# A transformer layer on eight cores: the weighted values of the visit before move behind the group's matmuls

## The edit

In each visit the call that issues the weighted values of the visit before moves from behind the scores to the end of the visit, behind the denominators, the unit for the bound, the group of projections and the part of the output projection. No other line changes.

```diff
@@ tensor(t), the loop over the visits
                 elif s == 1 and j == 11:
                     kb.then_inc(t_s2, 1)
-            if V:
-                weighted(V - 1)
             if j == 2 and V > 12:
                 denominators(V // 12 - 1)
             u = unit_in(V)
...
             if V in OUTS:
                 out_part(*OUTS[V])
+
+            if V:
+                weighted(V - 1)
         t.wait_ge(s_xb, NVIS)
         weighted(NVIS - 1)
```

## The program it belongs to

```python
x = x + attn(layernorm(x))            # x: (2, 4096, 2048), f32
x = x + ffn(layernorm(x))

def attn(x):
    q, k, v = heads(x @ Wq + bq), heads(x @ Wk + bk), heads(x @ Wv + bv)   # d=32 heads, h=64 wide
    scores = einsum('bdsh,bdth->bdst', q, k) / sqrt(32)
    weights = softmax(scores, axis=-1)
    feats = einsum('bdst,bdth->bdsh', weights, v)
    return merge(feats) @ Wo + bo

def ffn(x):                            # qlinear: x @ ((wq - 128) * scale).T
    return qlinear(silu(qlinear(x, wq_gate)) * qlinear(x, wq_up), wq_down)
```

## Where the time went without the edit

| | |
|---|---|
| time, three runs | 2827.03, 3025.44, 3296.51 us (median 3025.44) |
| the profiled execution | 2829.37 us, span of the slowest core 2827.8 us |
| spans of the eight cores | 2809.8 to 2827.8 us, granted clock 0.975 to 0.980 |
| TensorE matmuls busy (PE) | 2662.2 us, 94% |
| VectorE busy (DVE) | 1951.4 us, 69% |
| ScalarE busy (ACT) | 1805.5 us, 64% |
| GpSimd busy (POOL) | 461.1 us, 16% |

### Profiler output for the unedited kernel

One profiled execution on the slowest core, in us unless ns is written; L12 is line 12 of the kernel. 1 busy time (PEld: TensorE's weight loads), 2 busy tenths in 40 slices (PEclk: granted clock), 3 DMA queues, 4 the chain that ended last, 5 costly groups with the idle time before them and its releaser, 6 DMA issues.

```text
span 2827.8 us, 41948 instructions; the slowest of 8 cores (2809.8 to 2827.8 us)
## 1 busy us (share of the span) xinstructions
PE 2662.2 (94%) x14016; PEld 1065.6 (38%) x14016; DVE 1951.4 (69%) x1935; ACT 1805.5 (64%) x1938; POOL 461.1 (16%) x421
## 2 busy tenths in 40 slices
PE   4889999999999999999999995778999999999998
PEld 3533333333333333333333331224444444444443
DVE  5847877887887888788787786866766767631111
ACT  4637777778777777777777774445666655544420
POOL 3621111120120111111111112303000000001100
PEclk9989999999999999999999996889999999999999
DMA  8913213222311321222321217323555555578840
GB/s 249 277 21 42 38 25 40 41 26 36 47 30 28 45 36 27 44 34 25 44 36 25 42 23 201 97 71 113 87 89 90 89 84 83 88 149 159 145 113 30
DMA packets 128864, 210.16 MB, mean 74 GB/s; under 512 B 78480, under 2 KB 88208, under 8 KB 121616
## 3 DMA queue, kind: packets, MB, share of 16 engines
q0 software_dynamic: 28512, 104.87, 23.9%
q1 hardware_dynamic: 100144, 102.61, 14.8%
HBM read 272.70 MB, written 29.11 MB: 107 GB/s over the span
## 4 chain that ended last, share of the span: by engine, by line
PE 78%; ACT 6%; DVE 5%; DMA 4%; issue 4%; POOL 1%; SPq 1%; DVEq 0%; ACTq 0%; POOLq 0%
PE PSA L559 30%; PE PSA L755 18%; PE PSA L810 10%; PE PSA L672 7%; PE PSA L614 7%; DVE acc L1152 3%; ACT ptB L910 2%; ACT ptA L910 2%; PE PSA L730 2%; PE PSA L641 1%; DMA normD<-nmax 1%; DMA xst<-xb 1%; PE PSA L624 1%; ACT ptA L920 1%; DMA nbc<-normD 1%
## 5 line engine op out<-in xcount | busy, mean ns | idle before, releaser
L1152 DVE TENSOR_TENSOR acc<-acc,ptA 128x1536 f32<-128x1536 f32 (+1 forms) x352 | 587.0, 1667 | 268.1 <-ACT ptA L920 188.0
L1152 DVE TENSOR_TENSOR acc<-acc,ptB 128x1536 f32<-128x1536 f32 (+1 forms) x352 | 601.4, 1709 | 0.1
L920 ACT ACTIVATE ptA<-PSA,biasP 128x1536 bf16<-128x1536 f32 (+1 forms) x320 | 437.9, 1369 | 152.5 <-PE PSA L672 139.7
L559 PE MATMUL PSA<-lnxT,wvb 128*128 128x512 bf16 x2048 | 477.0, 380 | 0.0
L559 PE MATMUL PSA<-lnxT,wkb 128*128 128x512 bf16 x1920 | 450.2, 383 | 2.2 <-ACT lnxT L836 2.2
L920 ACT ACTIVATE ptB<-PSA,biasP 128x1536 bf16<-128x1536 f32 (+1 forms) x320 | 436.8, 1365 | 0.0
L672 PE MATMUL PSA<-qc,kc 64*128 64x512 bf16 x1024 | 299.8, 383 | 50.9 <-ACT ptB L920 27.9
L810 PE MATMUL PSA<-wdb,gu 128*128 128x512 bf16 x1408 | 305.1, 379 | 1.3 <-DVE gu L1197 0.8
L674 PE MATMUL PSA<-qc,kc 64*128 64x512 bf16 x1024 | 301.8, 386 | 0.0
L614 PE MATMUL PSA<-ptA,vc 128*64 128x512 bf16 x1024 | 298.8, 395 | 1.5 <-ACT ptB L910 1.5
L616 PE MATMUL PSA<-ptB,vc 128*64 128x512 bf16 x1024 | 298.9, 395 | 0.0
(11 more groups left out here) (112 smaller groups left out, 2916.5 us busy)
## 6 DMA issues: line engine op xcount, KB each, us to landing
xst<-xb SPq DMA_DIRECT2D x32, 1024.0 KB, 6.9
wr<-wg POOLq DMA_DIRECT2D x44, 512.0 KB, 8.0
wr<-wu POOLq DMA_DIRECT2D x44, 512.0 KB, 7.1
wdb<-wd POOLq DMA_DIRECT2D x44, 512.0 KB, 6.3
wvb<-wv POOLq DMA_DIRECT2D x16, 512.0 KB, 6.3
wqb<-wq POOLq DMA_DIRECT2D x16, 512.0 KB, 6.1
woD<-wo POOLq DMA_DIRECT2D x16, 512.0 KB, 10.0
res<-xb SPq DMA_DIRECT2D x8, 1024.0 KB, 12.7
```

The costliest lines, as they stand in the source:

```text
L559: i = t.matmul(bkf(bank), w[:, m * 128:(m + 1) * 128], lnx[:, 4 * tg:4 * tg + 4, m * 128:(m + 1) * 128], start=(m == 0), stop=(m == 15))
L920: s.activation(out=pt[V % 2][:, 0:w], in_=PSA[:, bank * 512:bank * 512 + w], func=AF.Exp, bias=biasP[p % 2][:, half:half + 1], scale=1.0). ...
L1152: v.tensor_tensor(out=dst, in0=dst, in1=src, op=ALU.add).then_inc(v_sm, 1)
```

## Timing with the edit

Slower: a run takes 1.9% more time than it did.

The changed kernel takes 2882.2 us (median of four executions, lowest 2880.53 us) against 2827.03 us for the fastest time before. The ratio of the new time to the old is 1.0192, with a 95% interval from 1.0162 to 1.0222: it is slower by some 54 us, and whether by more than 2% stays open. All ratios leave out the executions that a lower granted clock of one or both dies made clearly longer, and where the profile itself was of such an execution (the change in two visits alone, with one die near 0.89 and the other at 0.98), it is read on the other die.

A forecast was written before the change was run, and what follows sets the result against it. TensorE was taken to set the pace in the 384 attention visits. From the lowest time, 2827.03 us, a quarter of a 12 us ceiling, 3 us, was taken off, with no seam cost: 2824 us, range 2785 to 3030 us.

The forecast's parts named there:

- a gain of 3 us: TensorE's waits for exponentials (6.0 us) and maxima (3.1 us), scaled by 32/24: ceiling 12 us, a quarter of it expected.
- the upper end of the range: Whole kernel: 3030 us, leaving room for the spread of the three times of before, 2827 to 3297 us.
- the visits were read as a cycle: 384 attention visits: weighted values move ahead of scores, scores still follow the previous visit's exponentials, probability buffers still free in time.
- what it does to the exponentials: ScalarE in each visit: projection eviction, about 0.7 us, runs under weighted values and scores, so exponentials need not wait behind it.
- 84 us for dearer seams: Two new seams per visit, each 0.11 us dearer over 384 visits: about 2911 us; slower by over 2%, chance 0.07.
- TensorE sets the pace: 384 attention visits: a visit of three blocks runs without a hole on TensorE, taking some 5.08 us.
- the eviction moved 0.77 us ahead against the exponentials: ScalarE in each visit: the projection bank is finished some 0.77 us earlier against the exponentials.

## Afterwards

### Why the prediction was wrong

The forecast was a gain of 3 us, to 2824 us; some 54 us were lost. The measured 2882 us lies inside the stated range of 2785 to 3030 us, but by luck: the upper end of the range was set by the spread of the times of before, and no step of the forecast led there.

1. The main cause, shown: all projection groups accumulate in one PSUM bank, and a group may not start before ScalarE has evicted the one before it. The change uncovered this eviction at two places of each pass, visits 0 and 1, and there TensorE waits 0.77 us and 0.83 us, 46 us in 58 waits; with 14 short ones in visit 9 of a pair's second pass it is 49.0 us over the whole span, where the kernel before had no such wait. With the weighted values back in their old place in these two visits alone the ratio to the kernel before is 1.0005 (0.9969 to 1.0041) and the waits come to 2.9 us; with the change in these two visits alone TensorE waits 46.3 to 47.9 us for the eviction, and the lowest time is 2880.34 us.

2. The step that failed: the visits were read as a cycle, "group, scores, weighted" that becomes "group, weighted, scores", in which the same work lies between two groups. That is so in the plain visits that hold one group, and there a visit of three blocks takes 5.08 us in both kernels. But visit 0 holds the end of one group and the start of the next. The cycle was not drawn there, though the calls show it: the share of four matmuls closes the one group between the scores, and the next group is issued behind them in the same visit. Before, the weighted values lay between; after, one block of scores does.

3. The second half of the same error: the eviction was looked at only for what it does to the exponentials, and its other customer was left out. TensorE's wait for the bank at the start of a group did not show among the waits of the trace before, because other work covered all but 0.07 us of it in visit 0. From the rows: in the changed kernel the eviction starts 0.15 us behind the end of the last matmul that the trace models (1249.41 to 1249.56), takes 0.69 us, and the next group starts 0.24 us behind it, 1.08 us in all. Before, one block of scores and the weighted values, with the changes of tile shape between them, took about 1.0 us from the end of the share (1215.73 to 1216.74, counting 0.31 us from the start of the last weighted matmul at 1216.43), and the group began 0.07 us later. After, the block of scores covers 0.24 us, and 0.8 us show.

4. The copy of bank 6 was also left out. It stands ahead of the eviction in ScalarE's order of visit 1. Before, its weighted values had long been there, and it ran right behind the exponentials (at 1219.31); now they come at the end of visit 0, the copy waits 1.92 us for them, and the eviction behind it waits too. With the two exchanged in the changed kernel the wait of visit 1 vanished and the time fell to 2861.88 us, ratio to the kernel before 1.0111 (1.0063 to 1.016). With the weighted values back in their old place in visit 0 alone, 0.34 us of wait stayed in visit 1, where the scores alone lay between two groups, and the ratio was 1.0044 (1.0012 to 1.0075). The Trainium skill ("PSUM — Partial Sum Buffer", Engine vs sequencer instructions) says that ScalarE's queue is strictly first in, first out; the trace agrees: the eviction's bank was complete about 1.4 us before it started at 1255.51.

5. The way to a slower kernel that the prediction named, 84 us for dearer seams (a seam is the time that TensorE loses where one tile shape follows another), was not it. From group to weighted values the sixteen matmuls at 0.216 us leave about 0.11 us, and the two seams behind them 0.1 us each (0.31 us from start to start, where 0.21 to 0.22 us is the step), as in the order before.

6. What was right: TensorE sets the pace, the eviction moved 0.77 us ahead against the exponentials and stopped holding them up, and that was worth little. TensorE's idle time ahead of the scores fell by 2.2 us as a mean of the eight cores, near the 3 us of the forecast, though single cores lie 12 us apart in it (40.3 to 52.2 us before). The 4.1 us more ahead of the output projection outweigh it; what makes them wasn't tried.

The Trainium skill ("Perfetto Trace Analysis", Matmuls) says that independent groups of matmuls should rotate through PSUM banks, so that the eviction of one overlaps the matmuls of the next. In these visits this kernel doesn't, its eight banks being taken by six of scores, one of weighted values and one of groups, and no run here gave the groups a second bank. So the order of TensorE's work has to cover the eviction, and the 49 us are the price where it doesn't.

### What to carry to other kernels

Where one buffer is refilled as soon as it is drained, some other work of the engine that refills it covers the drain, and moving that work is a change of the cover even if no wait shows before. So list every place where a fill starts, at the irregular visits above all, and compare the work between the end of one fill and the start of the next with the drain and its two hand-offs (1.08 us here). A wait that the profile of before doesn't show may be covered almost to the last (here all but 0.07 us), and an instruction with a late input must not stand in the queue ahead of the drain.

### What the runs showed of the hardware

TensorE's change between row tiles (64*128), column tiles (128*64) and whole matmuls (128*128) cost about 0.1 us each way (0.31 us from start to start, where 0.21 to 0.22 us is the step), and the same in either order of the three; the prediction had kept a price of 84 us for a dearer order. The hand-off from TensorE's last matmul, by its modelled end, to ScalarE took 0.15 us, and that from ScalarE's eviction back to a waiting TensorE 0.24 us, together over a third of the 1.08 us that an eviction keeps its bank from the next group.
